# Feed-forward with sixteen experts: every expert on every token, or each token's four on sorted rows

## The chip, the cores and the metric

The kernel runs on one core of a Trainium2 chip. The metric is the device time of one execution in microseconds; the profile shows five engines (PE for matrix products, DVE, ACT, POOL, and SP, which issues transfers) and the DMA queues.

## The reference

The layer takes x of 4 x 1024 tokens with 256 values. It adds half of a feed-forward, then an attention, then half of the same feed-forward again, each on a layer-normalised x. Only the feed-forward changes in its working:

```
logits = x @ gate_w.T                      # 16 experts
w, idx = top_k(softmax(logits), 4);  w = w / sum(w)
scores = each token's four w at its four experts, zero at the other twelve
act = silu(x @ w1[e]) * (x @ w3[e])        # 256 -> 128, for each expert e
out = sum over e of scores[e] * (act @ w2[e])
```

So twelve of the sixteen experts count with weight zero for a token. All is float32.

## The kernel before

There are 32 tiles of 128 tokens. The residual `x_res` stays on the chip (SBUF) from the first load to the last store. A float32 product at full rate is made of three products in a faster format, `fp32r`: both sides are cut into a high part and a rest, and `three_passes` (L170) adds high x high, high x rest and rest x high.

`ffn` (L177) takes the tokens in 8 chunks of 4 tiles. For each chunk all 16 experts are computed. `up` on PE turns the stationary weights of an expert against 512 moving tokens (12 products of 512 columns); ACT takes silu of the one half, DVE multiplies, ACT and DVE cut the result in two; `down` makes 12 products of 256 columns; DVE's `add_half` adds each tile's result, times the token's score, into `x_res` (L433). Products of the next expert stand ahead of `down` of the one before, so PE always has work that waits for nobody. The router of the next chunk (normalising, transposes, logits, the choice of four) is spread over the experts of the present one by `prepare`; the softmax's exponentials run on POOL as a power (L290). The weights are loaded and cut once, in groups of two experts.

The order on each engine is the order in which the program is written. Each engine takes its instructions in that order and waits by semaphores.

After the first `ffn`, `project` computes queries, keys and values; its first chunk has been normalised during the last chunk of the `ffn`. `attention` follows, and then the second `ffn`, which stores the output chunk by chunk.

Of the kernel before, what the change touches and what calls it, by code (L numbers as in the profile page):

```python
# [21 lines left out]
BF16 = mybir.dt.bfloat16  # L22
ALU = mybir.AluOpType
# [3 lines left out]
P = 128  # L27
# [8 lines left out]
EPAD = 32  # L36
WCOLS = 2 * KT * INTER + D
WGROUP = 2
H, DH = 16, 16
# [5 lines left out]
EULER = 2.718281828459045  # L45
# [131 lines left out]
def ffn(nc, name, norm, x_in, x_res, ident, gate_w, w1, w3, w2, out):  # L177


    with ExitStack() as ctx:  # L180
# [8 lines left out]

        w_stage = sb("w_stage", [P, 2, WGROUP, WCOLS], F32)  # L190
        w_hi = sb("w_hi", [P, E, WCOLS], F32R)
        w_lo = sb("w_lo", [P, E, WCOLS], F32R)
        gate_rows = sb("gate_rows", [E, D], F32)
        gate_t = sb("gate_t", [P, KT, EPAD], F32)
        silu = sb("silu", [P, 2, CHUNK], F32)
        act_f = sb("act_f", [P, 2, CHUNK], F32)
        act_hi = sb("act_hi", [P, 2, CHUNK], F32R)
        act_lo = sb("act_lo", [P, 2, CHUNK], F32R)
        logit_t = sb("logit_t", [P, P], F32)
        logit = sb("logit", [P, CHUNK_TILES, E], F32)  # L200
        top8 = sb("top8", [P, CHUNK_TILES, 8], F32)
        shifted = sb("shifted", [P, CHUNK_TILES, E], F32)
        euler = sb("euler", [P, CHUNK_TILES * E], F32)
        expo = sb("expo", [P, CHUNK_TILES, E], F32)
        above = sb("above", [P, CHUNK_TILES, E], F32)
        n_above = sb("n_above", [P, CHUNK_TILES], F32)
        equal = sb("equal", [P, CHUNK_TILES, E], F32)
        place = sb("place", [P, CHUNK_TILES, E], F32)
        ones = sb("ones", [P, E], F32)
        total = sb("total", [P, CHUNK_TILES], F32)  # L210
        score = sb("score", [P, 2, CHUNK_TILES, E], F32)

        g_ps = ps("g_ps", [P, 2, HALF])
        u_ps = ps("u_ps", [P, 2, HALF])
        o_ps = ps("o_ps", [P, 2, HALF])

        x_loaded = [sem(f"x_loaded{c}") for c in range(CHUNKS)] if x_in is not None else []
        gate_loaded = sem("gate_loaded")
        w_loaded = [sem(f"w_loaded{i}") for i in range(2)]
        w_hi_ready = sem("w_hi_ready")  # L220
        w_lo_ready = sem("w_lo_ready")
        w_rest_ready = sem("w_rest_ready")
# [3 lines left out]
        logit_turned = sem("logit_turned")  # L226
        logit_copied = sem("logit_copied")
        logit_ready = sem("logit_ready")
        logit_taken = sem("logit_taken")
        shift_ready = sem("shift_ready")  # L230
        expo_ready = sem("expo_ready")
        first_expo_ready = sem("first_expo_ready")
        g_ready = sem("g_ready")
        u_ready = sem("u_ready")
        g_free = sem("g_free")
        u_free = sem("u_free")
        act_hi_ready = sem("act_hi_ready")
        act_lo_ready = sem("act_lo_ready")
        o_ready = [sem(f"o_ready{i}") for i in range(2)]
        o_free = [sem(f"o_free{i}") for i in range(2)]  # L240
        stored = sem("stored")

        block = ctx.enter_context(nc.Block())

        w_dmas = 2 * WGROUP + 1

        @block.sync
        def _(sp):
            def load_weights(g):
                if 2 <= g < 4:  # L250
                    sp.wait_ge(w_lo_ready, g - 1)
                if g >= 4:
                    sp.wait_ge(w_rest_ready, g - 3)
                n = KT * INTER
                for i, w in enumerate((w1, w3)):
                    for e in range(WGROUP):
                        sp.dma_start(w_stage[:, g % 2, e, i * n:(i + 1) * n].rearrange("p (k i) -> p k i", k=KT),
                                     w[g * WGROUP + e].rearrange("(k p) i -> p k i", p=P)).then_inc(w_loaded[g % 2], 16)
                es = slice(g * WGROUP, (g + 1) * WGROUP)
                sp.dma_start(w_stage[:, g % 2, :, 2 * n:], w2[es].rearrange("e p d -> p e d")).then_inc(w_loaded[g % 2], 16)  # L260

            sp.dma_start(gate_rows[:, :], gate_w).then_inc(gate_loaded, 16)
            if x_in is not None:
                x_view = x_in.rearrange("b (c j p) d -> (b c) p j d", p=P, j=CHUNK_TILES)
                sp.dma_start(x_res[:, 0:CHUNK_TILES, :], x_view[0]).then_inc(x_loaded[0], 16)
            load_weights(0)
            load_weights(1)
            if x_in is not None:
                for c in range(1, CHUNKS):
                    sp.dma_start(x_res[:, c * CHUNK_TILES:(c + 1) * CHUNK_TILES, :], x_view[c]).then_inc(x_loaded[c], 16)  # L270
            for g in range(2, E // WGROUP):
                load_weights(g)
            if out is not None:
                out_view = out.rearrange("b (c j p) d -> (b c) p j d", p=P, j=CHUNK_TILES)
                for c in range(CHUNKS):

                    sp.wait_ge(o_free[0], E * (c + 1) + 1)
                    sp.wait_ge(o_free[1], E * (c + 1) + 1)
                    sp.dma_start(out_view[c], x_res[:, c * CHUNK_TILES:(c + 1) * CHUNK_TILES, :]).then_inc(stored, 16)
                sp.wait_ge(stored, 16 * CHUNKS)  # L280

        @block.gpsimd
        def _(pool):
            norm.pool_start(pool)
            pool.memset(euler[:, :], EULER).then_inc(expo_ready, 1)
            pool.wait_ge(expo_ready, 1)

            def exponentials(k):
                pool.wait_ge(shift_ready, k + 1)
                pool.tensor_tensor(expo[:, :, :].rearrange("p j e -> p (j e)"), euler[:, :],  # L290
                                   shifted[:, :, :].rearrange("p j e -> p (j e)"), ALU.pow).then_inc(expo_ready, 1)

            norm.pool_root(pool, 0)
            for g in range(2, E // WGROUP):
                pool.wait_ge(w_hi_ready, g + 1)
                gs = slice(g * WGROUP, (g + 1) * WGROUP)
                pool.tensor_tensor(w_lo[:, gs, :], w_stage[:, g % 2, :, :], w_hi[:, gs, :].bitcast(F32),
                                   ALU.subtract).then_inc(w_rest_ready, 1)
                if g == 2:
                    norm.pool_root(pool, 1)  # L300
            exponentials(1)
            with pool.Fori(2, CHUNKS) as k:
                norm.pool_root(pool, k)
                exponentials(k)
            if out is None:
                norm.pool_root(pool, CHUNKS)

        @block.scalar
        def _(act):
            norm.scalar_start(act)  # L310
            act.sem_inc(g_free, 2)

            def prepare(k, par, e, router=True):

                if 3 <= e < 3 + CHUNK_TILES:
                    norm.scalar_copy(act, e - 3, k)
                if e == 7:
                    norm.scalar_hi(act, k, par)
                if e == 9 and router:
                    act.wait_ge(logit_turned, k + 1)  # L320
                    act.activation(logit_t[:, :], norm.turned[:, 0, 0:P], ACT.Copy).then_inc(logit_copied, 1)

            def expert(n, par):
                act.wait_ge(g_ready, n + 1)
                act.wait_ge(u_free, n + 1)
                act.activation(silu[:, par, :], g_ps[:, par, :], ACT.Silu).then_inc(g_free, 1)  # L326
                act.wait_ge(u_free, n + 3)
                act.wait_ge(o_ready[1], n + 1)
                act.activation(act_hi[:, par, :], act_f[:, par, :], ACT.Copy).then_inc(act_hi_ready, 1)  # L329

            def cut_weights(g):
                act.wait_ge(w_loaded[g % 2], 16 * w_dmas * (g // 2 + 1))
                act.activation(w_hi[:, g * WGROUP:(g + 1) * WGROUP, :], w_stage[:, g % 2, :, :],
                               ACT.Copy).then_inc(w_hi_ready, 1)

            cut_weights(0)
            for e in range(E):
                prepare(0, 0, e)
            act.wait_ge(shift_ready, 1)
            act.activation(expo[:, :, :], shifted[:, :, :], ACT.Exp).then_inc(first_expo_ready, 1)  # L340
            cut_weights(1)

            def chunk(c, prep, first=False, router=True):
                for e in range(E):
                    expert(c * E + e, e % 2)
                    if first and e % WGROUP == 0 and e // WGROUP + 2 < E // WGROUP:
                        cut_weights(e // WGROUP + 2)
                    if prep:
                        prepare(c + 1, (c + 1) % 2, e, router)
# [7 lines left out]
        def _(dve):  # L357
# [48 lines left out]
            def prepare(k, par, e, c=None):  # L406
# [10 lines left out]
                if c is not None:  # L417
                    return
# [1020 lines left out]
```

## Time and profile before

| | |
|---|---|
| median of 3 runs | 1835.83 us (1832.98 to 1837.97) |
| profiled execution, span from first to last instruction | 1831.1 us (the page gives no other time for it) |
| PE busy | 1744.1 us, 95% |
| DVE / ACT / POOL busy | 1402.1 / 767.9 / 406.2 us |
| mean granted TensorE clock | 0.976 |
| moved by DMA | 61.6 MB, mean 34 GB/s |

A timeline row is: start, length, engine, line, operation, destination and sources, count; in brackets how long the engine had been idle and who released it. Products are pipelined on PE: the length of one contains latency that the next one covers, so the time from start to start is what one costs in a stream. A float32 product that is not fp32r appears as two instructions. "SPq" is SyncE's queue issuing a transfer; the landing is later.

### The profile page before, as it was taken

What the parts mean: (1) busy time and instruction counts of PE and PEld (TensorE: products, weight loads), DVE (VectorE), ACT (ScalarE), POOL (GpSimd) and SP (SyncE); (2) the same over time, 40 slices, a digit from 0 to 9 for tenths busy, and PEclk for the clock granted to TensorE, in tenths of its full rate; (3) what the DMA queues carried; (4) which work ended last, traced back from release to release, by engine and by line L of the source; (5) the groups of instructions that cost most, each with busy time, mean ns of one, the idle gap of its engine ahead of it and who ended that gap; (6) DMA issues with size and microseconds to landing.
All of it is one profiled execution on the core that took longest, in us unless ns stands there. A gap on an engine that the chain in (4) does not pass through costs nothing. (4 is left out here: it accounts for less than half of the span.)

```text
span 1831.1 us, 36126 instructions
## 1 busy us (share of the span) xinstructions
PE 1744.1 (95%) x11788; PEld 1257.8 (69%) x11788; DVE 1402.1 (77%) x3046; ACT 767.9 (42%) x1122; POOL 406.2 (22%) x307
## 2 busy tenths in 40 slices
PE   5999999999998878999999999996999999999998
PEld 4888888888887662444334343434888888888887
DVE  6778778778777967888787787835787787787776
ACT  3432333332333551666566565673433333333322
POOL 2502202102110543222122122222422022022020
PEclk9999999999999995999999999997999999999999
DMA  6100000000001690234233243002200000000000
GB/s 196 35 1 1 0 0 0 0 0 0 0 1 23 158 241 17 37 48 59 37 54 53 37 66 42 3 1 75 65 13 1 11 11 0 11 11 0 11 12 12
DMA packets 61859, 61.58 MB, mean 34 GB/s; under 512 B 7380, under 2 KB 49464, under 8 KB 61752
## 3 DMA queue, kind: packets, MB, share of 16 engines
q1 hardware_dynamic: 61752, 60.16, 15.8%
q8 instruction: 67, 1.10, 0.3%
q14 instruction: 40, 0.33, 0.1%
HBM read 43.10 MB, written 16.78 MB: 33 GB/s over the span
## 5 line engine op out<-in xcount | busy, mean ns | idle before, releaser
L433 DVE SCALAR_TENSOR_TENSOR x_res<-ffn_o_ps,ffn_score,x_res 128x256 f32 (+1 forms) x1024 | 446.4, 478 | 12.3 <-issue 2.8
L1083 ACT ACTIVATE attn_prob<-attn_b_ps 128x1024 f32<-128x1024 f32 (+3 forms) x352 | 303.7, 870 | 217.2 <-PE attn_b_ps L1251 215.4
L329 ACT ACTIVATE ffn_act_hi<-ffn_act_f 128x512 fp32r<-128x512 f32 x256 | 161.9, 632 | 440.3 <-DVE ffn_act_f L442 440.3
L442 DVE TENSOR_TENSOR ffn_act_f<-ffn_u_ps,ffn_silu 128x512 f32<-128x512 f32 x256 | 177.0, 691 | 210.0 <-PE ffn_u_ps L174 204.2
L1129 DVE TENSOR_REDUCE attn_max_a<-attn_a_ps 128x1 f32<-128x512 f32 (+3 forms) x432 | 279.2, 669 | 70.5 <-PE attn_a_ps L1234 38.3
L172 PE MATMUL ffn_o_ps<-ffn_w_hi,ffn_act_hi 128*128 128x256 f32 x1024 | 289.8, 283 | 4.5 <-DVE ffn_act_lo L447 4.5
L174 PE MATMUL ffn_o_ps<-ffn_w_lo,ffn_act_hi 128*128 128x256 f32 x1024 | 289.8, 283 | 0.0
L173 PE MATMUL ffn_o_ps<-ffn_w_hi,ffn_act_lo 128*128 128x256 f32 x1024 | 289.5, 283 | 0.0
L326 ACT ACTIVATE ffn_silu<-ffn_g_ps 128x512 f32<-128x512 f32 x256 | 153.1, 598 | 290.3 <-PE ffn_g_ps L174 290.0
L1231 PE MATMUL attn_a_ps<-k_rows,q_rows 96*128 96x512 bf16 (+3 forms) x768 | 248.8, 347 | 22.0 <-DVEq L1121 7.5
L290 POOL TENSOR_TENSOR ffn_expo<-ffn_euler,ffn_shifted 128x64 f32<-128x64 f32 x14 | 147.7, 10548 | 511.3 <-DVE ffn_shifted L376 511.3
L172 PE MATMUL ffn_g_ps<-norm_xt_hi,ffn_w_hi 128*128 (+1 forms) x512 | 212.5, 415 | 1.2 <-DVE norm_xt_lo L166 1.2
L172 PEld LDWEIGHTS ffn_o_ps<-ffn_w_hi,ffn_act_hi 128*128 128x128 f32 x1024 | 193.7, 189 | 16.3 <-issue 3.9
L172 PE MATMUL ffn_u_ps<-norm_xt_hi,ffn_w_hi 128*128 (+1 forms) x512 | 203.5, 398 | 0.0
L173 PE MATMUL ffn_g_ps<-norm_xt_hi,ffn_w_lo 128*128 (+1 forms) x512 | 203.5, 398 | 0.0
L174 PE MATMUL ffn_g_ps<-norm_xt_lo,ffn_w_hi 128*128 (+1 forms) x512 | 203.4, 397 | 0.0
L174 PE MATMUL ffn_u_ps<-norm_xt_lo,ffn_w_hi 128*128 (+1 forms) x512 | 202.0, 395 | 0.0
L173 PE MATMUL ffn_u_ps<-norm_xt_hi,ffn_w_lo 128*128 (+1 forms) x512 | 201.7, 394 | 0.0
L173 PEld LDWEIGHTS ffn_o_ps<-ffn_w_hi,ffn_act_lo 128*128 128x128 f32 x1024 | 194.4, 190 | 10.6
L1231 PEld LDWEIGHTS attn_a_ps<-k_rows,q_rows 96*128 96x128 bf16 x768 | 74.7, 98 | 180.0 <-DVE attn_max_a L1129 103.6
L174 PEld LDWEIGHTS ffn_o_ps<-ffn_w_lo,ffn_act_hi 128*128 128x128 f32 x1024 | 194.3, 190 | 0.0
L1275 PE MATMUL attn_o_ps<-attn_prob,attn_v_now 128*17 128x256 f32 (+1 forms) x2560 | 186.9, 365 | 0.0
(118 smaller groups left out, 2388.1 us busy)
## 6 DMA issues: line engine op xcount, KB each, us to landing
qk_parts<-proj_cut SPq DMA_DIRECT2D x32, 384.0 KB, 3.0
k_rows<-qk_parts SPq DMA_DIRECT2D x96, 128.0 KB, 4.6
q_rows<-qk_parts SPq DMA_DIRECT2D x96, 128.0 KB, 7.0
ffn_w_stage<-in_L_ffn_w_dram SPq DMA_DIRECT2D x64, 128.0 KB, 2.6
x_res<-in_L_attn_x_dram SPq DMA_DIRECT2D x8, 512.0 KB, 7.8
ffn_w_stage<-in_L_ffn_w_dram SPq DMA_DIRECT2D x16, 256.0 KB, 3.3
out_dram<-x_res SPq DMA_DIRECT2D x8, 512.0 KB, 2.9
q_rows<-attn_max_parts SPq DMA_DIRECT2D x32, 8.0 KB, 1.8
```

What stands on the lines that cost most here:

```text
L172: pe.matmul(out, a_hi, b_hi, start=first, stop=False)
L173: pe.matmul(out, a_lo, b_hi, start=False, stop=False)
L174: return pe.matmul(out, a_hi, b_lo, start=False, stop=last)
L290: pool.tensor_tensor(expo[:, :, :].rearrange("p j e -> p (j e)"), euler[:, :], shifted[:, :, :].rearrange("p j e -> p (j e)"), ALU.pow).th ...
L326: act.activation(silu[:, par, :], g_ps[:, par, :], ACT.Silu).then_inc(g_free, 1)
L329: act.activation(act_hi[:, par, :], act_f[:, par, :], ACT.Copy).then_inc(act_hi_ready, 1)
L433: ins = dve.scalar_tensor_tensor(xs, o_ps[:, half, (j % 2) * D:(j % 2 + 1) * D].rearrange("p (a d) -> p a d", a=1), score[:, bass.ds(par, ...
L442: dve.tensor_tensor(act_f[:, par, :], u_ps[:, par, :], silu[:, par, :], ALU.mult).then_inc(u_free, 1)
L1083: act.activation(prob[PROB[kt]][:, h:h + heads, prob_at(kt, kt * P):prob_at(kt, S)], b_ps[:, slot, :].rearrange("p (h t) -> p h t", h=head ...
L1129: dve.tensor_reduce(dst, a_ps[:, bank, 0:heads * keys].rearrange("p (h k) -> p h k", h=heads), AX.X, ALU.max).then_inc(a_free, 1)
L1231: ins = pe.matmul(a_ps[:, bank, i * keys:end], q_rows[q][0:SROWS, h0 + i, qt * P:(qt + 1) * P], k_rows[q][0:SROWS, h0 + i, first:first + k ...
L1275: ins = pe.matmul(o_ps[32 * h:32 * h + DH + 1, at:end], v_now[:, q, kt, h * (DH + 1):(h + 1) * (DH + 1)], prob[PROB[kt]][:, h, prob_at(kt, ...
```

## The change

The feed-forward works in 4 blocks of 8 tiles. Within a block the router finds each token's four experts, and two small products on PE (L728, L729) count, over the tokens, how many rows each expert has before this one. From that DVE computes for each token four row numbers in a list sorted by expert, in which each expert's part is filled up to whole tiles of 128 rows; 47 tiles are always enough, and always computed. POOL writes each normalised token four times into that list in DRAM with indirect transfers (`scatter`, 32 per block). SyncE loads the list back in pairs of tiles; PE transposes them, multiplies them by the expert's weights, whose number it reads into a register from SBUF (`expert`), transposes the activation and makes the down product in plain float32. The result goes to a second list in DRAM. POOL gathers each token's four rows (`gather`, 32 per block), and DVE adds them with their weights into `x_res` (`combine`).

The front of block m+1 (normalising, router, row numbers) is spread over the 24 pairs of block m. On POOL each block has a square root, half of the gathers of block m-1, the scatter of m+1, and the other half of the gathers. On SyncE the load of pair n+4 stands ahead of the store of pair n. In the first `ffn` the two lists for the scatter are first filled with zeros. The exponentials move from POOL to ACT. `project` normalises its own first chunk, and the loops over the blocks are written out in full.

```diff
+STAGES = 4
+BT = 8
+BLOCKS = TILES // BT
+SLOT_TILES = BT * TOP_K + E - 1
+PAIRS = (SLOT_TILES + 1) // 2
+ROWS = 2 * PAIRS * P
+N = BLOCKS * PAIRS
+GU = 2 * INTER
+XS_RING, Y_RING, G_RING = 4, 3, 4
-def ffn(nc, name, norm, x_in, x_res, ident, gate_w, w1, w3, w2, out):
+def ffn(nc, name, x_in, x_res, ident, before_b, ones_b, gate_w, w1, w3, w2, xs_dram, ys_dram, out):
...
+        def combine_at(m, p):
+            events = []
+            if 1 <= m < BLOCKS and p in (14, 16):
+                events.append((m - 1, p - 14))
+            if 2 <= m < BLOCKS and p in (4, 6):
+                events.append((m - 2, p))
+            if m == BLOCKS - 1 and p in (18, 20):
+                events.append((m - 1, p - 14))
+            return events
...
+            def clear(i):
+                if i == 0:
+                    sp.wait_ge(zero_ready, 1)
+                at = xs_dram[i].rearrange("(p q) d -> p (q d)", p=P)
+                zero = gathered[:, :, :, :].rearrange("p r k d -> p (r k d)")
+                for c in range(0, ROWS // P * D, G_RING * TOP_K * D):
+                    sp.dma_start(at[:, c:c + G_RING * TOP_K * D], zero).then_inc(xs_zeroed[i], 16)
...
+            def load_slots(n):
+                b, p = divmod(n, PAIRS)
+                if p == 0:
+                    sp.wait_ge(scattered, 16 * BT * TOP_K * (b + 1))
+                if n >= XS_RING:
+                    sp.wait_ge(xs_turned, n - XS_RING + 1)
+                t = tiles_of(n)
+                sp.dma_start(xs[:, n % XS_RING, 0:t, :],
+                             xs_dram[b % 2][2 * p * P:(2 * p + t) * P, :].rearrange("(j q) d -> q j d", q=P)
+                             ).then_inc(xs_loaded[n % XS_RING], 16)
+            def store_slots(n):
+                b, p = divmod(n, PAIRS)
+                t = tiles_of(n)
+                sp.wait_ge(y_copied, n + 1)
+                sp.dma_start(ys_dram[b][2 * p * P:(2 * p + t) * P, :].rearrange("(j q) d -> q j d", q=P),
+                             y[:, n % Y_RING, 0:t, :]).then_inc(y_stored[n % Y_RING], 16)
+            for n in range(XS_RING):
+                load_slots(n)
+            for n in range(N):
+                if n + XS_RING < N:
+                    load_slots(n + XS_RING)
+                store_slots(n)
...
+            def scatter(b):
+                pool.wait_ge(index_ready, b + 1)
+                if b >= 2:
+                    pool.wait_ge(xs_turned, (b - 1) * PAIRS)
+                elif x_in is not None:
+                    pool.wait_ge(xs_zeroed[b], 16 * (ROWS // P // (G_RING * TOP_K)))
+                for i in range(BT):
+                    for k in range(TOP_K):
+                        pool.indirect_dma_start(xs_dram[b % 2], bass.IndirectOffsetOnAxis(index[:, b, i, k:k + 1], 0),
+                                                xn[:, i, :], None, bounds_check=ROWS - 1,
+                                                oob_is_err=False).then_inc(scattered, 16)
+            def gather(b, tiles):
+                for r in range(Y_RING):
+                    stores = len([n for n in range((b + 1) * PAIRS) if n % Y_RING == r])
+                    pool.wait_ge(y_stored[r], 16 * stores)
+                for i in tiles:
+                    t = b * BT + i
+                    if t >= G_RING:
+                        pool.wait_ge(combined, TOP_K * (t - G_RING + 1 + (t + 1) % 2))
+                    for k in range(TOP_K):
+                        pool.indirect_dma_start(gathered[:, t % G_RING, k, :], None, ys_dram[b],
+                                                bass.IndirectOffsetOnAxis(index[:, b, i, k:k + 1], 0),
+                                                bounds_check=SLOT_TILES * P - 1, oob_is_err=False
+                                                ).then_inc(row_gathered[t % G_RING], 16)
+            square_root(0)
+            scatter(0)
+            for m in range(BLOCKS):
+                if m + 1 < BLOCKS:
+                    square_root(m + 1)
+                if m >= 1:
+                    gather(m - 1, range(0, BT // 2))
+                if m + 1 < BLOCKS:
+                    scatter(m + 1)
+                if m >= 1:
+                    gather(m - 1, range(BT // 2, BT))
+            gather(BLOCKS - 1, range(BT))
...
+                dve.wait_ge(prefix_taken, b + 1)
+                steps.then(dve.tensor_tensor(row[:, :, :], row[:, :, :], chosen[:, :, :], ALU.mult))
+                for i in range(BT):
+                    ins = dve.max(row8[:, i, :], row[:, i, :])
+                steps.then(ins)
+                dve.tensor_scalar(index[:, b, :, :], row8[:, :, 0:TOP_K], 1.0, None, ALU.subtract).then_inc(index_ready, 1)
...
+                if p == 3:
+                    dve.wait_ge(root_ready, b + 2)
...
+                    if b:
+                        dve.wait_ge(scattered, 16 * BT * TOP_K * b)
...
+                if p == 9:
+                    router(b)
+                if p == 10:
+                    choose(b)
+                if p == 11:
+                    weigh(b)
+                if p == 12:
+                    place_rows(b)
+                if p == 13:
+                    place_experts(b)
+                    place_scores(b)
...
+                        dve.scalar_tensor_tensor(x_res[:, t, :], gathered[:, t % G_RING, k, :], weight[:, b, i + j, k:k + 1],
+                                                 x_res[:, t, :], ALU.mult, ALU.add).then_inc(combined, 1)
...
+                if s == 21:
+                    pe.wait_ge(chosen_ready, b + 1)
+                    flat = chosen[:, :, :].rearrange("p i e -> p (i e)")
+                    pe.matmul(f_ps[:, 0:P], before_b[:, :], flat, start=True, stop=True)
+                    pe.matmul(f_ps[:, P:2 * P], ones_b[:, :], flat, start=True, stop=True).then_inc(prefix_ready, 1)
...
+            def turn_slots(n):
+                pe.wait_ge(xs_loaded[n % XS_RING], 16 * (n // XS_RING + 1))
+                if n >= 2:
+                    pe.wait_ge(xs_lo_ready, n - 1)
+                for j in range(tiles_of(n)):
+                    for h in range(KT):
+                        at = (j * KT + h) * P
+                        ins = pe.transpose(xt_ps[:, n % 2, at:at + P], xs[:, n % XS_RING, j, h * P:(h + 1) * P], ident[:, :])
+                ins.then_inc(xs_turned, 1)
+            def expert(n, j):
+                b, p = divmod(n, PAIRS)
+                return pe.value_load(expert_of[0:1, b % 2, 2 * p + j:2 * p + j + 1], min_val=0, max_val=E - 1)
+            def up(n, of):
+                pe.wait_ge(xs_lo_ready, n + 1)
+                if n >= 2:
+                    pe.wait_ge(act_ready, n - 1)
+                for j in range(tiles_of(n)):
+                    for h in range(KT):
+                        at = (j * KT + h) * P
+                        hi, lo = (t[:, bass.ds(of[j], 1), h, :, :].rearrange("p a i c -> p (a i c)") for t in (w_hi, w_lo))
+                        ins = three_passes(pe, gu_ps[:, n % 2, j, :], xs_hi[:, n % 2, at:at + P], xs_lo[:, n % 2, at:at + P],
+                                           hi, lo, h == 0, h == KT - 1)
+                ins.then_inc(gu_ready, 1)
+            def turn_act(n):
+                pe.wait_ge(act_ready, n + 1)
+                if n >= 1:
+                    pe.wait_ge(act_t_ready, n)
+                for j in range(tiles_of(n)):
+                    ins = pe.transpose(at_ps[:, j * P:(j + 1) * P], act_f[:, n % 2, j, :], ident[:, :])
+                ins.then_inc(act_turned, 1)
+            def down(n, of):
+                pe.wait_ge(act_t_ready, n + 1)
+                if n >= 2:
+                    pe.wait_ge(y_copied, n - 1)
+                for j in range(tiles_of(n)):
+                    ins = pe.matmul(y_ps[:, n % 2, j, :], act_t[:, n % 2, j * P:(j + 1) * P],
+                                    w_down[:, bass.ds(of[j], 1), :].rearrange("p a d -> p (a d)"), start=True, stop=True)
+                ins.then_inc(y_ready, 1)
...
+            used = {}
+            for n in range(-2, N + 1):
+                m, p = divmod(n, PAIRS)
+                more = n >= 0 and m + 1 < BLOCKS
+                if more:
+                    front(m + 1, 2 * p)
+                if n + 2 < N:
+                    turn_slots(n + 2)
+                if 0 <= n + 1 < N:
+                    if (n + 1) % PAIRS == 0:
+                        pe.wait_ge(expert_ready, (n + 1) // PAIRS + 1)
+                    used[n + 1] = [expert(n + 1, j) for j in range(tiles_of(n + 1))]
+                    up(n + 1, used[n + 1])
+                if more:
+                    front(m + 1, 2 * p + 1)
+                if 0 <= n < N:
+                    turn_act(n)
+                if 0 <= n - 1 < N:
+                    down(n - 1, used.pop(n - 1))
...
+            sp.sem_clear(done_with)
...
+            stats(0)
+            apply(0)
```

On PE, one expert on one chunk before. `ffn_g_ps` and `ffn_u_ps` take the two up products, `ffn_o_ps` the down product; repeats of each three passes are left out.

```order
L172 MATMUL ffn_g_ps<-norm_xt_hi,ffn_w_hi 128x512
L173 MATMUL ffn_g_ps<-norm_xt_hi,ffn_w_lo 128x512
L174 MATMUL ffn_g_ps<-norm_xt_lo,ffn_w_hi 128x512
...
L172 MATMUL ffn_u_ps<-norm_xt_hi,ffn_w_hi 128x512
...
L172 MATMUL ffn_o_ps<-ffn_w_hi,ffn_act_hi 128x256
L173 MATMUL ffn_o_ps<-ffn_w_hi,ffn_act_lo 128x256
L174 MATMUL ffn_o_ps<-ffn_w_lo,ffn_act_hi 128x256
```

Nothing but products stands there. One pair of slot tiles now, for two tiles (`ffn_xt_ps` is a transposed list tile, `ffn_at_ps` a transposed activation, `ffn_y_ps` the down product):

```order
L738 MATMUL ffn_xt_ps<-ident,ffn_xs 128x128 x4
L743 TENSOR_LOAD ffn_expert_of
L743 ISA x2
...
L181 ISA
L181 MATMUL ffn_gu_ps<-ffn_w_hi,ffn_xs_hi 128x256
L182 MATMUL ffn_gu_ps<-ffn_w_hi,ffn_xs_lo 128x256
L183 REGISTER_ALU
L183 MATMUL ffn_gu_ps<-ffn_w_lo,ffn_xs_hi 128x256
...
L762 MATMUL ffn_at_ps<-ident,ffn_act_f 128x128 x2
L770 ISA
L770 MATMUL ffn_y_ps<-ffn_w_down,ffn_act_t 128x256
```

The three passes occur four times in a pair, with half the columns; two reads of an expert's number and register work stand between them. On POOL, the loop over chunks before (`norm_root` is the square root, `ffn_expo` the exponentials):

```order
L121 TENSOR_TENSOR norm_root<-norm_veps,norm_power 128x4 [waits norm1_veps_ready]
L290 TENSOR_TENSOR ffn_expo<-ffn_euler,ffn_shifted 128x64 [waits ffn1_shift_ready]
```

There POOL had two instructions per chunk. Now, from the square root for block 2 (asked for in block 1) to that for block 3; `xs_dram` is the list for the experts, `ffn_gathered` what comes back:

```order
L405 TENSOR_TENSOR ffn_root<-ffn_veps,ffn_power 128x8 [waits ffn1_veps_ready]
L429 DMA ffn_gathered<-ys_dram,ffn_index 128x256 [waits ffn1_y_stored2,ffn1_y_stored1,ffn1_y_stored0]
L429 DMA ffn_gathered<-ys_dram,ffn_index 128x256 x15
L415 DMA xs_dram<-ffn_xn,ffn_index 6144x256 [waits ffn1_xs_turned,ffn1_index_ready]
L415 DMA xs_dram<-ffn_xn,ffn_index 6144x256 x31
L429 DMA ffn_gathered<-ys_dram,ffn_index 128x256 [waits ffn1_y_stored2,ffn1_combined,ffn1_y_stored1,ffn1_y_stored0]
L429 DMA ffn_gathered<-ys_dram,ffn_index 128x256 x3
...
L405 TENSOR_TENSOR ffn_root<-ffn_veps,ffn_power 128x8 [waits ffn1_veps_ready]
```

Between two square roots stand 64 indirect transfers, 16 of them between the scatter and the second square root.

## Rows read from the trace of the kernel before

**Rows 1.** The page: PE's total, its busy tenths in 40 slices, granted clock.

```profile
PE 1744.1 (95%) x11788; PEld 1257.8 (69%) x11788; DVE 1402.1 (77%) x3046; ACT 767.9 (42%) x1122; POOL 406.2 (22%) x307
...
PE   5999999999998878999999999996999999999998
...
PEclk9999999999999995999999999997999999999999
```

**Rows 2.** Windows: start:end, length, each engine's busy us (instructions), PE clock, DMA share, GB/s.

```profile
140.00:350.00 210.00, 210.00 (x1241) 183.74 (x1240) 165.44 (x402) 67.38 (x115) 34.66 (x6) 1.00 0.00 0
```

**Rows 3.** Timeline of SyncE's issues: start, length, first and last of each stage.

```profile
2.81 0.40 SPq L262 DMA_DIRECT2D ffn_gate_rows<-in_L_ffn_gate_w_dram  x1
...
583.20 0.37 SPq L635 DMA_DIRECT2D proj_w_stage<-in_L_attn_WQ_dram  x1
...
1256.14 0.35 SPq L262 DMA_DIRECT2D ffn_gate_rows<-in_L_ffn_gate_w_dram  x1
...
1827.83 0.37 SPq L279 DMA_DIRECT2D out_dram<-x_res  x1
```

**Rows 4.** Timeline of PE, end of an expert's up and start of a down product.

```profile
361.71 0.40 PE L173 MATMUL ffn_u_ps<-norm_xt_hi,ffn_w_lo 128*128 x1
361.95 0.40 PE L174 MATMUL ffn_u_ps<-norm_xt_lo,ffn_w_hi 128*128 x1
362.18 0.28 PE L172 MATMUL ffn_o_ps<-ffn_w_hi,ffn_act_hi 128*128 128x256 f32 x1
362.30 0.28 PE L173 MATMUL ffn_o_ps<-ffn_w_hi,ffn_act_lo 128*128 128x256 f32 x1
```

**Rows 5.** Timeline of PE in the attention: eight float32 transposes.

```profile
1243.30 1.06 PE L1295 MATMUL attn_b_ps<-ident,attn_o_sb 128*128 128x128 f32 x8 [1.23 <-ACT attn_o_sb L1092]
```

**Rows 6.** Line 1312, a float32 product: ns min/median/max, first and last start.

```profile
L1312 PE MATMUL attn_a_ps<-attn_wo_block,attn_z_t x32: 592/592/1222, 869.8 to 1254.6; 128*128 128x512 f32 x32
```

**Rows 7.** Lines by form: count, busy us, mean ns, idle before.

```profile
L433 DVE SCALAR_TENSOR_TENSOR x_res<-ffn_o_ps,ffn_score,x_res 128x256 f32 x768 | 334.9, 478 | 11.7 <-issue 2.8 <-PE ffn_o_ps L174 0.7
...
L442 DVE TENSOR_TENSOR ffn_act_f<-ffn_u_ps,ffn_silu 128x512 f32<-128x512 f32 x256 | 177.0, 691 | 210.0 <-PE ffn_u_ps L174 204.2 <-ACT ffn_silu L326 3.4 <-DVE ffn_above L393 2.3
...
L326 ACT ACTIVATE ffn_silu<-ffn_g_ps 128x512 f32<-128x512 f32 x256 | 153.1, 598 | 290.3 <-PE ffn_g_ps L174 290.0
...
L155 ACT ACTIVATE norm_xt<-norm_turned 128x256 f32<-128x256 f32 x96 | 34.9, 382 | 11.4 <-PE norm_turned L146 11.2
```

**Rows 8.** Windows, while the input is loaded.

```profile
12.00:16.00 4.00, 3.23 (x24) 1.81 (x24) 2.68 (x5) 2.68 (x6) 0.00 (x0) 1.00 1.10 349
```

**Rows 9.** Timeline of SyncE: four weight loads issued.

```profile
3.73 2.04 SPq L257 DMA_DIRECT2D ffn_w_stage<-in_L_ffn_w_dram  x4
```

**Rows 10.** Timeline of POOL: two passes and four clearings.

```profile
358.02 10.55 POOL L290 TENSOR_TENSOR ffn_expo<-ffn_euler,ffn_shifted 128x64 f32<-128x64 f32 x1 [42.24 <-DVE ffn_shifted L376]
384.06 1.01 POOL L121 TENSOR_TENSOR norm_root<-norm_veps,norm_power 128x4 f32<-128x4 f32 x1 [15.50 <-DVE norm_veps L112]
...
690.94 13.87 POOL L993 MEMSET k_rows<- 2x4096 bf16 x4
```

**Rows 11.** Timeline of DVE in the router: four small ones, dependent steps, four scans.

```profile
17.34 0.41 DVE L374 MAX8 ffn_top<-ffn_logit 128x8 f32<-128x16 f32 x4 [0.15 <-DVEq L372]
...
18.06 0.22 DVE L384 TENSOR_TENSOR ffn_equal<-ffn_logit,ffn_top 128x64 f32<-128x64 f32 x1
...
18.31 0.22 DVE L385 TENSOR_REDUCE ffn_n_above<-ffn_above 128x4 f32<-128x64 f32 x1
...
18.57 0.69 DVE L388 TENSOR_TENSOR_SCAN ffn_place<-ffn_ones,ffn_n_above,ffn_equal 128x16 f32<-128x16 f32 x4
```

**Rows 12.** Timeline of ACT: transposed tiles copied at the start, two and two.

```profile
12.67 0.81 ACT L155 ACTIVATE norm_xt<-norm_turned 128x256 f32<-128x256 f32 x2 [0.76 <-PE norm_turned L146]
...
13.90 0.81 ACT L155 ACTIVATE norm_xt<-norm_turned 128x256 f32<-128x256 f32 x2 [0.41 <-PE norm_turned L146]
```

**Rows 13.** DMA issues by line: count, KB each, median us to landing.

```profile
ffn_w_stage<-in_L_ffn_w_dram SPq DMA_DIRECT2D x64, 128.0 KB, 2.6
```

**Rows 14.** Timeline: a table load on ACT, and PE's first product after the first feed-forward.

```profile
19.69 1.28 ACT L326 ACT_TABLE_LOAD   x1
...
587.73 0.79 PE L172 MATMUL proj_qk_ps<-norm_xt_hi,proj_w_hi 128*128 128x512 f32 x1 [5.75 <-DVE proj_w_lo L745]
```

More of the change, by code:

```diff
@@ L205, in ffn @@
[L205 to L217, printed above, removed]
+        gate_t = sb("gate_t", [P, KT, E], F32)
@@ L271, in _ @@
-            for g in range(2, E // WGROUP):
-                load_weights(g)
-            if out is not None:
[L274 to L280, printed above, removed]
+                x_view = x_in.rearrange("b (j p) d -> b p j d", p=P)
@@ new lines, in _ @@
+            if out is not None:
+                out_view = out.rearrange("b (j p) d -> b p j d", p=P)
+                for b in range(BLOCKS):
+                    for half in range(2):
+                        js = slice(half * BT // 2, (half + 1) * BT // 2)
+                        sp.wait_ge(combined, TOP_K * (b * BT + (half + 1) * BT // 2))
+                        sp.dma_start(out_view[b][:, js, :], x_res[:, b * BT + js.start:b * BT + js.stop, :]).then_inc(stored, 16)
+                sp.wait_ge(stored, 16 * 2 * BLOCKS)
@@ L336, in _ @@
             cut_weights(0)
[L337 to L340, printed above, removed]
             cut_weights(1)
[L343 to L349, printed above, removed]
@@ L488, in _ @@
-            per = chunk(0, True, True)
-            with dve.Fori(1, CHUNKS - 1) as c:
-                at = steps.n
-                steps.base = (c - 1) * per
-                chunk(c, False, True)
-                assert steps.n - at == per
-            chunk(CHUNKS - 1, False, out is None, 0)
-            n = CHUNKS * E
-            for half in range(2):
-                add_half(n - 1, CHUNKS - 1, (CHUNKS - 1) % 2, E - 1, half)
+                    cut_weights(1)
+                front(0, p)
@@ new lines, in _ @@
+            for g in range(2, WGROUPS):
+                cut_weights(g)
+            for n in range(-2, N + 1):
+                m, p = divmod(n, PAIRS)
+                if n + 2 < N:
+                    cut_slots(n + 2)
+                if 0 <= n + 1 < N:
+                    gate(n + 1)
+                if n >= 0 and m + 1 < BLOCKS:
+                    front(m + 1, p)
+                if n >= 0:
+                    for b, i in combine_at(m, p):
+                        combine(b, i)
+            for i in range(0, BT, 2):
+                combine(BLOCKS - 1, i)
@@ L555, in _ @@
-            for e in range(E):
-                prepare(0, e)
-            def chunk(c, first, prep, router=True):
-                for e in range(E):
-                    n = c * E + e
-                    up(n, e % 2, c % 2, e, c)
-                    if e or not first:
-                        down(n - 1, (e + 1) % 2, (e + E - 1) % E)
-                    if prep:
-                        prepare(c + 1, e, router)
-            chunk(0, True, True)
-            with pe.Fori(1, CHUNKS - 1) as c:
-                chunk(c, False, True)
@@ L574 @@
+        return last
 class Rows:
```

596 lines of the change are left out of this document (343 added, 253 removed).

## The prediction

> **What bounds the kernel now.** I read the page's totals and slices first. PE is busy 95% of the span, and only the slices at the start, around 580 us and around 1250 us fall clearly below full [rows 1]. The windows inside the feed-forward say it outright: in 140 to 350 us PE is busy 210.00 of 210.00 us at full granted clock, DVE 165, ACT 67, POOL 35, and DMA moves nothing [rows 2]. Then SyncE's issues mark the stages: the first feed-forward runs from 2.8 to 583.2 us (580), the second from 1256.1 to the end at 1831.1 (575) [rows 3]. Together they are 63% of the span; everything between stays as it is except for the seam before the projection. Last, the PE timeline gives the pitch from start to start: 0.23 us for a product with 512 columns, 0.12 us with 256 [rows 4]. One expert on one chunk is 12 of each, 2.80 + 1.44 = 4.24 us, and 128 of them make 543 us of each feed-forward.
>
> **What the change takes from PE.** A block is 8 tiles (1024 tokens), and its sorted rows always fill 47 slot tiles, worked in 24 pairs (the last is half). Per pair PE issues 12 fp32r products of 256 columns (12 x 0.12 = 1.44), 6 float32 transposes and 2 float32 down products. Eight float32 transposes took 1.06 us from first start to last end, the last alone 0.27, so the pitch is 0.112 us [rows 5]: 0.67. A float32 product of 512 columns stands in the trace as two instructions of 592 ns [rows 6] where fp32r takes 400 [rows 4]; 0.40 less a pitch of 0.23 is 0.17 of latency, so each needs 0.42, and each half of a 256-column one 0.21: 4 x 0.21 = 0.85. A pair is 2.98 us (with rounding) and a block 23.5 x 2.98 = 70 us. The next block's 16 transposes and 32 small float32 instructions add about 5 us (48 x 0.11). So PE alone would need 4 x 75 = 300 us instead of 543. That is the prize: some 490 us in both.
>
> **What stands beside it.** ACT per pair: two passes of 512 columns (0.60) and two of 256 (0.38), 1.96 us. DVE: one pass of 512 (0.69) and one of 256 (0.48), 1.17 us, plus 32 adds of 0.48 per block, which replace 128 of them [rows 7]. Both stay under PE on average. DMA: a block loads and stores 47 tiles of 128 KB and scatters and gathers 32, 158 x 0.131 = 20.7 MB. From 12 to 16 us DMA moved 349 GB/s [rows 8], and at that rate this is 59 us of a block, under PE. At half the rate it would be 118 us and would bind; I take the measured one, which had rows of the same size.
>
> **The term that decides: t, POOL's time for one indirect transfer.** There are 64 per block, 512 in all, each of 128 rows of 1 KB, issued one behind the other on POOL. No row of before has one. The nearest rows: SyncE issues an ordinary transfer in 0.51 us (four in 2.04) [rows 9], and POOL's smallest pass over 128 partitions that reads data takes 1.01 us, its dearest 10.55 [rows 10]. POOL must do both, read an index per partition and form the transfer: overlapped 1.01, in sequence 1.52. I take the middle, t = 1.25 us; the ends 0.51 and 10.55 are far, and 1.01 is the nearest row. The Trainium skill (DMA: Bandwidth & Descriptors, Anatomy of one DMA) puts about 2.0 us of fixed cost on a POOL transfer, most of it completion and not issue. No row here shows it; taken as time on POOL, t = 2.0 would give 1753 + 0.75 x 352 = 2017 by the sum below, which is about rival B.
>
> **The sum, for one feed-forward.**
> Head, until the first block's indices stand. DVE's router, choice and placing are about 22 dependent steps and 24 small ones; a step is 0.25 us on 64 columns, I take 0.30 on 128, and four small ones take 0.41 to 0.69 [rows 11]: 9.6 us. The 8 tiles pass through one PSUM buffer: with two buffers ACT took two tiles in 1.23 us [rows 12], with one I take 1.2 each: 9.6. Before that ACT cuts two weight groups. Second feed-forward: weights 7 us, cuts 2, so indices at 9 + 19 = 28 us. First: SyncE waits for POOL's clearing of a 16 KB row (about 3.5 us, as for 4096 columns [rows 10]), then 6.3 MB of zeros (18 us at 349 GB/s) go ahead of the weights: indices at 53 us on the trace's clock.
> First scatter: 32t, and 3 us until it has landed (a 128 KB load lands in 2.6 [rows 13]).
> Blocks 0 and 1: the next block's indices come 13 pairs into the block. 4 us to fill, 13 x 2.98 = 39, 5 of front work, 5 in which PE's counting product (L728) waits for DVE's choice, behind an ACT table load of 1.28 [rows 14], and 4 of DVE backlog: 57 us. The scatter of 32t and 3 us follow; SyncE waits for it in front of the next loads, with the stores of the last four pairs queued behind, so PE soon runs dry. Period 60 + 32t (100 us), above the 80 us that PE would take.
> Block 2: POOL's square root stands behind 16 gathers, and DVE wants its result 13 us into the block; 4 us of adds come too. 64 + 32t + (16t - 10) = 54 + 48t (114).
> Block 3: no scatter; 24 pairs, fill, adds, store: 88.
> Tail: the last block's 32 gathers and adds with no products above them: 32t + 7, and 3 for the last store of the output in the second.
> Sum: head + 3 + 32t + 2(60 + 32t) + 54 + 48t + 88 + 32t + 7 = head + 272 + 176t. With t = 1.25 it is head + 492: the first ends at 545 instead of 583, but the projection's first chunk is no longer normalised under the feed-forward's last products: about 13 us where PE now waits 5.75 [rows 14], so +7. The second takes 28 + 492 + 3 = 523 instead of 575. Net -31 - 52 = -83: a span of 1748. The page has no time of its own beside the span, and the median of the three runs is 4.7 us above it; carried over, 1753 us. So of 490 us some 400 go back to POOL's queue. Each 0.1 us on t is 35 us on the kernel, and it breaks even at t = 1.25 + 83/352 = 1.49.
> Register reads in PE's queue (two per pair) I cost at nothing: the transposes and down products issued ahead of them keep the array busy for 0.45 + 0.85 = 1.3 us.
>
> **Rivals.**
> A. The transfer is cheap, t at 1.01 or less. For: the 1.01 us row includes a power, which POOL does slowly (10.55 us for 64 columns). Against: it handles 4 columns, not 128 addresses. 1753 - 0.24 x 352 = 1669; at 0.51 the periods meet PE's floor of 80 and the kernel comes to about 1360.
> B. POOL's queue costs more than PE gives back: t above 1.49, where it decides. For: no row shows POOL forming 128 addresses, and its work per element is slow. At 2.04 (a read pass and a pass for the addresses, 1.01 each) it is 1753 + 0.79 x 352 = 2031, slower than before. Against: only the distance to the rows.
> C. The expert's number stalls PE: products cannot issue until two registers have been read and checked. The nearest price in the rows is a queue's own work on one instruction, 0.51 us [rows 9]; two per pair not hidden add 1.02: 13 to each of three index times and 24 to the last block, 64 per feed-forward, so 1881. For: they stand directly before the products that use them. Against: the 1.3 us of work ahead.
> By the Trainium skill (same page, Latency and other measured facts) a register read has a floor of about 600 ns; no row here shows one; with it C would be 1753 + 2 x 76 = 1905.
> That the change does not do what it says I leave out: the 47 tiles per block do not depend on the data.
>
> **How the numbers follow.** Forecast (t from 1.1 to 1.45, reads hidden) 0.34, A 0.25, B 0.28, C 0.13. Within 0.3% (5.5 us, about what a measurement of this kernel tells from no change) is the sliver around t = 1.49: 0.03. Faster is the forecast and A, less most of the sliver: 0.57. Slower is B and C, less the rest of it: 0.40. The range reaches to t = 0.8 (1595) and to B's 2031; 1595 to 2035. The forecast's own range is 1700 to 1825.
>
> **What would show it.** Right: POOL's indirect transfers about 1.25 us apart, SyncE's first load of blocks 1 to 3 waiting for the scatter, PE busy near 60% in the feed-forward with gaps of 20 to 30 us per block, and a tail of some 47 us with POOL alone. Step by step: pairs of 2.98 us between gaps, indices at 53 and 28 us, block periods near 100, 100, 114 and 88. Wrong: pairs well above 3 us with PE waiting on its own sequencer (C), DMA engines full throughout, or a granted clock that falls to the lower level inside the pairs.

## The result, and the profile after

The changed kernel takes 1977.5 us (median of 4 runs, 1973.8 to 1987.3) against 1836.8 beside it: a ratio of 1.079 [1.075, 1.082]. I had forecast 1753 and faster. The profiled execution has a span of 1972.0 us, 141 more than before [rows 1].

POOL first. The timeline of POOL (start and duration in us, engine, line, operation, idle time before it and its releaser) holds the term on which the forecast was to turn, at the first scatter, at the first instruction of the next three and at the first of the feed-forward's last 32 gathers:

```profile
54.68 1.18 POOL L415 DMA_INDIRECT xs_dram<-ffn_xn,ffn_index  x1 [39.63 <-DVE ffn_index L593]
56.16 1.12 POOL L415 DMA_INDIRECT xs_dram<-ffn_xn,ffn_index  x1 [0.31 <-issue]
...
174.24 1.03 POOL L415 DMA_INDIRECT xs_dram<-ffn_xn,ffn_index  x1 [57.10 <-DVE ffn_index L593]
...
301.07 1.02 POOL L415 DMA_INDIRECT xs_dram<-ffn_xn,ffn_index  x1 [39.25 <-DVE ffn_index L593]
...
433.77 1.02 POOL L415 DMA_INDIRECT xs_dram<-ffn_xn,ffn_index  x1 [24.93 <-DVE ffn_index L593]
...
607.50 1.00 POOL L429 DMA_INDIRECT ffn_gathered<-ys_dram,ffn_index  x1 [12.88 <-DMA ys_dram<-ffn_y]
```

A transfer is about 1.0 us of work and 0.3 of issue, so t is 1.3 (forecast 1.25), and the first index comes at 54.7 (forecast 53). The later ones are late. SyncE's first load of each block, from its timeline:

```profile
98.63 0.37 SPq L370 DMA_DIRECT2D ffn_xs<-xs_dram  x1
...
216.70 0.36 SPq L370 DMA_DIRECT2D ffn_xs<-xs_dram  x1
...
344.47 0.36 SPq L370 DMA_DIRECT2D ffn_xs<-xs_dram  x1
...
476.94 0.36 SPq L370 DMA_DIRECT2D ffn_xs<-xs_dram  x1
```

Taken from these, the indices stand 76, 84 and 89 us into their blocks (forecast 57, 57, 64), and the blocks last 118, 128, 132 and, up to the gather at 607.5, 131 us (forecast 100, 100, 114, 88): 107 us too long in the first feed-forward. In the second they last 118, 125, 128 and 128: 97 too long. Block 3 has no index for a next block, and yet it is 43 and 40 us over its 88. That is 204 of the 224 us between the forecast span of 1748 and this one.

Where a pair's time goes is seen on PE. This is PE's timeline during the second scatter, two pairs (x4 groups four instructions; most products and the rows of other engines are left out). Under it stand two rows of the windows: start:end, length, busy time of PE, PE's weight loads, DVE, ACT and POOL with counts, granted clock, DMA share, GB/s.

```profile
188.95 0.66 PE L738 MATMUL ffn_xt_ps<-ident,ffn_xs 128*128 128x128 f32 x4 [1.10 <-DMA ffn_xs<-xs_dram]
190.64 0.38 PE L181 MATMUL ffn_gu_ps<-ffn_w_hi,ffn_xs_hi 128*128 x1 [1.03 <-issue]
190.86 0.28 PE L182 MATMUL ffn_gu_ps<-ffn_w_hi,ffn_xs_lo 128*128 x1
191.22 0.28 PE L182 MATMUL ffn_gu_ps<-ffn_w_hi,ffn_xs_lo 128*128 x1
191.57 0.35 PE L182 MATMUL ffn_gu_ps<-ffn_w_hi,ffn_xs_lo 128*128 x1
192.16 0.42 PE L182 MATMUL ffn_gu_ps<-ffn_w_hi,ffn_xs_lo 128*128 x1
192.58 0.63 PE L762 MATMUL ffn_at_ps<-ident,ffn_act_f 128*128 128x128 f32 x2
193.00 1.91 PE L770 MATMUL ffn_y_ps<-ffn_w_down,ffn_act_t 128*128 x4
194.71 0.77 PE L738 MATMUL ffn_xt_ps<-ident,ffn_xs 128*128 128x128 f32 x4
...
196.97 1.03 PE L770 MATMUL ffn_y_ps<-ffn_w_down,ffn_act_t 128*128 x4
199.28 0.33 PE L738 MATMUL ffn_xt_ps<-ident,ffn_xs 128*128 128x128 f32 x1 [1.28 <-DMA ffn_xs<-xs_dram]
```
```profile
184.00:210.00 26.00, 20.29 (x114) 17.00 (x113) 5.73 (x11) 10.22 (x22) 19.90 (x21) 0.85 0.59 199
...
191.60:194.70 3.10, 3.10 (x13) 2.65 (x12) 0.42 (x1) 0.77 (x2) 2.41 (x3) 0.50 0.41 147
```

Two pairs take 10.33 us (188.95 to 199.28) instead of 5.96. PE waits 1.28 us for a load, 1.03 for its own queue in front of L181, and from 191.6 to 194.7 us PE runs at the lower of its two levels (1.2 GHz, granted clock 0.50): L182, every third product, goes from 0.36 to 0.59 us apart, and the four down instructions take 1.91 us, where they take 1.03 at 196.97. The granted clock from 184 to 210 us is 0.85. Over the whole kernel PE's list of waits (us in total, times, longest) says:

```profile
PE ffn_xt_ps L738 <- DMA ffn_xs<-xs_dram: 214.6, 68, 52.7
PE ffn_gu_ps L181 <- issue: 95.5, 109, 1.3
```

Eight of the 68 are the starts of blocks, where in blocks 1 to 3 PE idles only 4.7 to 6.2 us in the first feed-forward and 4.3 to 12.7 in the second (forecast: gaps of 20 to 30): pairs and index are both slow, so neither waits long for the other.

### The profile page after: what moved, and what is told of

Its sections match the earlier page's. It is cut to its first block and busy times, and to the rows that moved or that the text cites. A ratio compares the mean times of both kernels' runs of the same rounds, so it can differ in the third digit from the quotient of the medians.

```text
span 1972.0 us, 33261 instructions
## 1 busy us (share of the span) xinstructions
PE 1387.4 (70%) x9780; PEld 938.9 (48%) x9780; DVE 985.5 (50%) x2330; ACT 794.4 (40%) x1364; POOL 737.1 (37%) x788
## 5 line engine op out<-in xcount | busy, mean ns | idle before, releaser
L415 POOL DMA_INDIRECT xs_dram<-ffn_xn,ffn_index x256 | 258.6, 1010 | 381.9 <-DVE ffn_index L593 306.3
L429 POOL DMA_INDIRECT ffn_gathered<-ys_dram,ffn_index x256 | 262.9, 1027 | 243.9 <-DMA ys_dram<-ffn_y 134.0
L181 PE MATMUL ffn_gu_ps<-ffn_w_hi,ffn_xs_hi 128*128 x752 | 253.2, 337 | 117.1 <-issue 95.5
L738 PE MATMUL ffn_xt_ps<-ident,ffn_xs 128*128 128x128 f32 x752 | 130.6, 300 | 214.8 <-DMA ffn_xs<-xs_dram 214.6
L183 PE MATMUL ffn_gu_ps<-ffn_w_lo,ffn_xs_hi 128*128 x752 | 233.7, 311 | 0.0
L181 PEld LDWEIGHTS ffn_gu_ps<-ffn_w_hi,ffn_xs_hi 128*128 128x128 f32 x752 | 162.0, 215 | 150.5 <-issue 150.3
L182 PE MATMUL ffn_gu_ps<-ffn_w_hi,ffn_xs_lo 128*128 x752 | 233.0, 310 | 0.0
L770 PE MATMUL ffn_y_ps<-ffn_w_down,ffn_act_t 128*128 x752 | 222.7, 424 | 0.0
L1495 PE MATMUL attn_b_ps<-q_rows,k_rows 98*128 98x512 bf16 (+3 forms) x768 | 184.5, 328 | 0.3 <-ACT attn_prob L1327 0.3
L183 PEld LDWEIGHTS ffn_gu_ps<-ffn_w_lo,ffn_xs_hi 128*128 128x128 f32 x752 | 164.5, 219 | 0.0
L182 PEld LDWEIGHTS ffn_gu_ps<-ffn_w_hi,ffn_xs_lo 128*128 128x128 f32 x752 | 163.9, 218 | 0.0
```

The costliest lines, as they stand in the source:

```text
L181: pe.matmul(out, a_hi, b_hi, start=first, stop=False)
L182: pe.matmul(out, a_lo, b_hi, start=False, stop=False)
L183: return pe.matmul(out, a_hi, b_lo, start=False, stop=last)
L415: pool.indirect_dma_start(xs_dram[b % 2], bass.IndirectOffsetOnAxis(index[:, b, i, k:k + 1], 0), xn[:, i, :], None, bounds_check=ROWS - 1, ...
L429: pool.indirect_dma_start(gathered[:, t % G_RING, k, :], None, ys_dram[b], bass.IndirectOffsetOnAxis(index[:, b, i, k:k + 1], 0), bounds_c ...
L738: ins = pe.transpose(xt_ps[:, n % 2, at:at + P], xs[:, n % XS_RING, j, h * P:(h + 1) * P], ident[:, :])
```

## The experiments

Two theories. **L**: a load of `ffn_xs` is issued too late. Its buffer has long been free, but on SyncE it stands behind the store of the pair before, so it starts about one pair ahead of its use, and it takes 3.0 us to land (median; up to 5.4). SyncE's timeline shows it:

```profile
185.50 0.36 SPq L378 DMA_DIRECT2D ys_dram<-ffn_y  x1
185.90 0.47 SPq L370 DMA_DIRECT2D ffn_xs<-xs_dram  x1
...
195.58 0.36 SPq L378 DMA_DIRECT2D ys_dram<-ffn_y  x1
195.98 0.47 SPq L370 DMA_DIRECT2D ffn_xs<-xs_dram  x1
```

PE waits at 188.95 for the load issued at 185.90 and at 199.28 for the one issued at 195.98; the buffer of the first had been read by 170.3 us, some 16 us before its refill was issued. **R**: the two register reads in PE's queue (rival C) set the pair. Each run is timed against the kernel before on its own chip.

**e1, the reads moved.** `used[n + 2] = [expert(n + 2, j) ...]` behind `up(n + 1, ...)`, instead of `used[n + 1]` in front of it.

> The two register reads of a pair stand behind the products of the pair before instead of in front of their own. PE's idle time before L181 put down to issue is 95.5 us over 109 pairs (0.88 each). Theory R (the reads decide): it falls under 20 us and the time to about 1890. Theory L (late loads of ffn_xs decide, 76.0 us in 15 waits in the first 250 us of the blocks): the issue time falls but half of it comes back as longer waits for the loads; 1930 to 1950.

1913.0 us, ratio 1.041 [1.037, 1.045]. The issue time before L181 is gone, 49.7 us of it are now before L762 (87 times), and the load waits rise from 214.6 to 253.0. The time lies between the two theories.

**e2, no read at all.** `return (2 * p + j) // 3` for `value_load`; with the reads goes the register work that uses them, so the two are not told apart.

> No register is read: slot tile s uses expert s // 3, a constant of the program, so the feed-forward multiplies rows by other experts' weights. R: as in the run before, 1890, issue gaps gone. L: 1930 to 1950. If this is faster than the run with the reads moved, moving does not hide them.

1882.0 us (one run). The load waits rise to 298.0 us in 104. The time is just under R's 1890, so R is part of it. But of the 95.5 us of issue time 38 (e1) and 83 (e2) come back as waits for loads. Most of the gain is elsewhere: for the same 9780 instructions PE is busy 1387.4 us in the changed kernel, 1345.5 in e1 and 1311.6 in e2 (from the pages), which accounts for 42 of 59 and 76 of 92 us between the spans. It fits products that run at the full clock more often (mean granted clock 0.874, 0.886 and 0.885).

**e3, stores issued by ACT.** `store_slots` moves from SyncE's loop to behind `copy_y(n - 1)` on ACT.

> ACT issues the stores of ffn_y behind its own copy, SyncE the loads alone, so a load no longer stands behind the store of the pair before and is issued some two pairs earlier. L: the waits of PE for ffn_xs inside a block (some 100 of 214.6 us) go, and the 3.0 and 7.1 us rhythm with them; time 1840 to 1880. R: pairs stay at 4 us or more, 1950 or above.

1857.1 us, ratio 1.013 [1.010, 1.015]: L as expected. The same rows of e3's list of waits:

```profile
PE ffn_xt_ps L738 <- DMA ffn_xs<-xs_dram: 210.6, 8, 52.5
...
PE ffn_gu_ps L181 <- issue: 31.1, 71, 1.2
```

The waits inside blocks are gone (65 us in the changed kernel, not the 100 I had put); those at the starts of blocks 1 to 3 have grown to 17 and 18 us. And the issue time in front of L181 falls to a third, though the reads stand where they stood.

**e4, both edits.**

> Both edits. If pairs of 2.98 us at full granted clock are what is left (theory P: the forecast's sum was right but for these two waits), blocks take 100, 100, 114 and 88 us and the time comes near 1753 to 1790. If PE's clock or the front work holds the pairs at 4 us, 1850 or above.

1836.9 us, ratio 1.003 [1.001, 1.004]: 140 of the 224 us are found, and no more; the time lies between the two expectations. The rows of e4's list of waits:

```profile
PE ffn_xt_ps L738 <- DMA ffn_xs<-xs_dram: 209.3, 8, 53.3
...
PE ffn_f_ps L728 <- DVE ffn_chosen L555: 46.6, 8, 6.4
...
PE ffn_at_ps L762 <- issue: 20.8, 31, 1.5
```

All eight waits are block starts now, and those of blocks 1 to 3 are 17 us each. The last of three rows of the windows and the pair's first transposes from PE's timeline, during a scatter, show the pair nearly as forecast: 3.1 us at full granted clock.

```profile
209.00:213.00 4.00, 0.63 (x3) 0.63 (x4) 0.00 (x0) 0.00 (x0) 0.00 (x0) 0.50 0.53 169
213.00:225.00 12.00, 11.13 (x72) 10.11 (x71) 4.98 (x11) 6.28 (x14) 0.00 (x0) 0.86 0.54 152
290.00:312.00 22.00, 17.81 (x123) 15.62 (x122) 9.12 (x20) 11.31 (x24) 16.82 (x18) 1.00 0.59 201
```
```profile
212.37 1.11 PE L738 MATMUL ffn_xt_ps<-ident,ffn_xs 128*128 128x128 f32 x4 [17.32 <-DMA ffn_xs<-xs_dram]
...
299.81 0.49 PE L738 MATMUL ffn_xt_ps<-ident,ffn_xs 128*128 128x128 f32 x3
302.80 0.60 PE L738 MATMUL ffn_xt_ps<-ident,ffn_xs 128*128 128x128 f32 x4
305.94 0.38 PE L738 MATMUL ffn_xt_ps<-ident,ffn_xs 128*128 128x128 f32 x2
```

So with the gaps inside the pairs the lower clock has gone from this stretch; it comes back behind the 17 us wait at a block's start (0.50 from 209 to 213 us, 0.86 from 213 to 225). What is left is the index, 67 to 70 us into the block. The timelines of ACT and DVE at pair 10 show one reason:

```profile
259.21 1.28 ACT L458 ACT_TABLE_LOAD   x1
...
260.50 0.31 ACT L458 ACTIVATE ffn_expo<-ffn_shifted 128x128 f32<-128x128 f32 x1
260.83 1.28 ACT L472 ACT_TABLE_LOAD   x1
262.12 0.38 ACT L472 ACTIVATE ffn_silu<-ffn_gu_ps 128x256 f32<-128x256 f32 x1
262.54 0.42 DVE L680 TENSOR_TENSOR ffn_act_f<-ffn_gu_ps,ffn_silu 128x256 f32<-128x256 f32 x1 [2.63 <-ACT ffn_silu L472]
...
265.35 0.29 DVE L555 TENSOR_TENSOR ffn_chosen<-ffn_above,ffn_equal 128x128 bf16<-128x128 f32 x1
265.70 0.10 PEld L728 LDWEIGHTS ffn_f_ps<-ffn_chosen,before_b 128*128 128x128 bf16 x1 [6.59 <-DVE ffn_chosen L555]
```

The router's exponential loads a table and the next silu another; silu holds DVE's gating, which stands in front of the choice, which holds PE.

**e5, the exponential later** (`if s == 24:` for `if s == 20:`, with the weighting behind it).

> On the kernel with both edits: ACT's exponential of the router goes from half-step 20 to 24, behind the index (DVE's weighting from pair 11 to 13). Theory F (a block lasts as long as its index takes, plus 32 transfers, plus 3): the 6.4 us wait of PE's counting product (L728) falls to about 3.5, the index of each block comes 3 to 4 us sooner, six times: 1810 to 1818. Rival P (PE's own work sets the period): no change, 1837.

1837.6 us, ratio 1.000 [0.998, 1.002], index again at 68 (167.39 - 99.21): my expectation failed. L728's wait fell to 4.1, as expected, but half-step 24 is still ahead of the silu of pair 13, and DVE's placing of rows stands behind that: DVE waits 2.62 us for it directly before the placing. The edit moved the stall along the same path.

**e6, the index earlier.** Router and choice `if p == 8:`, counting `if s == 19:`, placing `if p == 9:`, the exponential as in e5, so now behind the index.

> As the run before, and router and choice stand at pair 8, the counting product at half-step 19, the placing at pair 9 instead of 12. F: the index comes 52 to 55 us after a block's first load instead of 68, six blocks of 14 us: 1745 to 1765. P: 1820 or above.

1746.8 us, ratio 0.952 [0.949, 0.954]: faster than both kernels. The next block's index comes 51 us into block 0 (150.04 - 98.65), and the waits at the starts of blocks 1 to 3 of the first feed-forward fall from 17 us to 6.3, 6.0 and 4.8:

```profile
98.65 0.37 SPq L370 DMA_DIRECT2D ffn_xs<-xs_dram  x1
...
150.04 1.03 POOL L407 DMA_INDIRECT xs_dram<-ffn_xn,ffn_index  x1 [34.09 <-DVE ffn_index L593]
...
195.64 1.12 PE L737 MATMUL ffn_xt_ps<-ident,ffn_xs 128*128 128x128 f32 x4 [6.30 <-DMA ffn_xs<-xs_dram]
```

**e7, half the scatter.** `for k in range(TOP_K // 2):`, and half the count in the two waits on it.

> On the kernel with both edits: only the rows of the first two of a token's four experts are scattered, 16 transfers a block; the other slot rows stay as they were, so the output is not the reference's. F: 20.6 us less in each of 8 scatters, until PE's own work binds at about 95 us a block: 1680 to 1710. P: 1790 or above.

1700.7 us (one run). In the first feed-forward the scatters for blocks 1 to 3 start 95.5 and 95.7 us apart (112.9 and 112.6 in e4), and PE waits for a load only at the two heads: F, down to PE's own work of 96 us.

**e8, more buffers alone.** `XS_RING, Y_RING, G_RING = 6, 3, 4`; to have semaphores for two more buffers, each feed-forward no longer makes those that it does not use.

> The changed kernel with 6 buffers for ffn_xs instead of 4 and nothing else: loads still stand behind stores on SyncE but two pairs sooner. L: the waits inside a block go as they did when ACT issued the stores, 1860 to 1900, the difference being that SyncE's wait for the scatter now holds up the stores of six pairs. If waits stay, the lead was not the cause: above 1950.

1847.2 us (one run; before 1837.8 there). The load waits are eight in number again (213.8 us): it was the lead, not the queue. The issue time before L181 falls here too, to 20.2 us over 59. My price for SyncE's blocked stores was not seen.

**e9, stores by ACT and no reads.**

> ACT issues the stores, and slot tile s uses expert s // 3 as a constant (other experts' weights, no register read). If the reads moved behind the products cost nothing more (theory H), 1837 as with both edits; if they still cost as they did without the store edit (1913 against 1882), some 15 to 30 us less, 1807 to 1822.

1817.7 us (one run; before 1841.2 there): the moved reads, with the register work that goes with them, still cost some 20 us or more; theory H falls.

**e10, the earlier index alone.**

> The changed kernel with the earlier index alone; loads and reads as they were. Theory F with pairs of 4.5 to 5 us: four pair times less to each of six indices and 4 us less head, 100 to 130 us, 1850 to 1880. If a late index was only a symptom of the late loads (rival), under 90 us as with the fast pairs: 1890 or above.

1909.6 us (one run; before 1841.2 there): 68 less than the changed kernel, where the same edit gave 90 beside the others. By the bounds set ahead this is the rival's side. At the starts of blocks 1 to 3 PE waits at most 2.7 us for the load; there the slow pairs bind and the index no longer does. F's 100 to 130 was too much, since it let the whole index gain through.

## Why the prediction was wrong

**Right.** t (1.3 for 1.25), the tail (607.5 to 654.9 us, 47.4; forecast 47), the first head (98.6 us to the first load; forecast 96), and the form of the sum, period = index + 32t + 3, which the first block of e6 shows (51 + 43 = 94) and e7 supports (16 transfers fewer, 17 us less). The change does what it says. The second head was 8 us late (79.5 us to its first load for 71). The Trainium skill (DMA: Bandwidth & Descriptors, Anatomy of one DMA) puts about 2.0 us of fixed cost on such a transfer, most of it completion. The trace agrees that most of it is not POOL's: 1.3 us on POOL, and 3.0 (scatter) to 3.3 us (gather) from issue to landing. That the measured 1977.5 lies inside the range of 1595 to 2035 is luck: its upper end stood for rival B, a dear transfer.

**The step that failed** is the time of an index within a block: "13 pairs of 2.98 us" in "4 to fill, 39, 5 of front work, 5 for L728, 4 of backlog: 57". The same pitch of 2.98 us stands in the 88 us of block 3, which took 131 and 128, and in "the 80 us that PE would take", which came to 96 where PE alone bound (e7). Three parts of it:

1. Pairs do not follow one another at 2.98 us. That is their work, and e4 shows it where no front work stands between (3.1), but I let the loads through at DMA's mean rate and never asked when SyncE issues one. "With the stores of the last four pairs queued behind" was my sentence on the block's end; the reverse, each load behind a store, holds in every pair. e3 takes 120 us away, e8 130. The sum also had every product at the full clock: of the 118 us between the spans of the changed kernel and e3, 69 are PE's busy time on the same 9780 instructions (1387.4 to 1318.0), the other 49 its idle time.
2. "Register reads in PE's queue I cost at nothing." They cost 64 us by e1 and 95 by e2 alone. The 1.3 us of work ahead is not there when a load is late: at 188.95 PE has been idle for 1.10 us, so only the transposes (0.66) stand before the reads. 0.88 us remained on average (95.5 / 109), a little under the 1.02 of rival C. With the loads in time and the reads unmoved it is 0.44 (e3) and 0.34 (e8), so most of this gap followed from part 1: both edits give 140, not 120 + 64. C was the mechanism in part, below its forecast price of 128 us. The Trainium skill (same page, Latency and other measured facts) has a floor of about 600 ns for a `tensor_load`, the name that the trace gives to such a read (TENSOR_LOAD, L743); two would take 1.2, an estimate. No row shows a read alone; transposes and gap together are 1.5 us, which does not speak against it.
3. With both gone the index is still at 67 to 70 us (forecast 57, 57, 64). Two pairs are turned and multiplied after the first load before the block's count begins, some 10 us and not 4; the pairs with front work take 4.2 to 5.5 us, and L728's stall is 6.4 us for 5. How the excess divides among these and the lower clock behind the wait at the block's start was not separated. So e4's blocks last 110, 114, 113 and 100 us (435 in all in the second feed-forward), 34 and 33 us over the forecast. With 12 us in the two heads and 5 in the seam before the projection this is the whole rest of 1837 - 1753 = 84. e6 takes most of it out and lands at 1747. That this is near the 1753 is luck: it has another program, whose index comes 51 to 55 us into its blocks.

Rivals A, a cheap transfer, and B, to which I gave most of "slower", did not happen (t was 1.3); C, with 0.13, was at least on the path that failed. That the granted clock would fall inside the pairs stood only in the list of what would show me wrong; in e4, without the gaps, it did not fall there. No run changes the clock alone: that the 69 us of busy time in e3's gain are the clock is argued from the pages and the clock's rows, not shown.

## What to carry to other kernels

A ring of buffers gives less lead than its size (here about one pair with four buffers) if the load that refills it stands in an in-order queue behind a store that waits for later work: more buffers or another queue for the stores gave the lead back. For each load read where its issue stands, not when its buffer is free. Where one stage needs a result from inside another, price that result's own path through every engine's program order; the mean load of the engines did not show it here. And look again after each wait removed: here each edit alone uncovered the next one, and short waits cost more than their length, since products behind them ran at the lower clock.

## What the runs showed of the hardware

An indirect transfer of 128 rows of 1 KB occupies POOL for about 1.3 us whether it scatters or gathers (256 of each, mean 1010 and 1027 ns, and 0.30 of issue). After two gaps of 1.10 and 1.03 us (before 188.95 and 190.64 above) PE ran at the lower level from 191.6 to 194.7 us (granted clock 0.50). Those two pairs, with 2.3 us of waiting in them, took 10.33 us; two pairs of e4 without a wait took 6.13 (299.81 to 305.94), 4.2 less. Two register reads behind four transposes (0.66 us) left PE idle for 0.88 us on average where the transposes had often waited for their load (95.5 us, 109 times), 0.44 where ACT issued the stores (31.1 us, 71 times).
